# A two-layer transformer block on one core: operands of the first head group written and loaded ahead of attention, those of the other three during it

## The chip, the cores and the metric

The kernel runs on one core of one Trainium2 chip. The metric is the device time of one execution in microseconds (us). Several executions are timed, and the median is given; one further execution is profiled.

## What is computed

Two layers. Layer 0 takes x of 2048 tokens by 128 dimensions through a layernorm, causal attention with 16 query heads and 4 key-value heads of 8 dimensions each (so four head groups of four query heads) with a linear position bias, times the silu of a mixture of 16 experts in which each expert picks its 128 best tokens. Layer 1 is a layernorm, an RWKV recurrence, and a mixture of 8 experts of which each token picks two, with a shared expert.

```python
xn = layernorm(x)
q, k, v = xn @ Wq + bq, xn @ Wk + bk, xn @ Wv + bv          # 16 query heads, 4 key-value heads of 8
scores = einsum('bhgqd,bhkd->bhgqk', q, k) * scale + slopes * (key - query), causal
s = softmax(scores) @ v @ Wo + bo
logits = (rmsnorm(xn) * norm_weight) @ router_weight.T + router_bias
_, idx = top_k(logits.T, 128)                               # per expert, 16 experts
g = silu(sum over experts of gate * fc2(gelu(fc1(rmsnorm(xn)[idx]))) / sum of gates)
x = x + s * g
...
x = x + rwkv(layernorm(x)) * silu(top-2 mixture of 8 experts + shared expert)
```

## The kernel before

**Operands of attention.** The score of a query and a key is one bf16 matmul whose contraction rows hold more than the 8 dimensions of a head: 12 rows of bias (positions, slopes, the negative row maxima) and 48 rows of products (8 dimensions by 6 products), since q and k are each written as a sum of three bf16 parts. Row by row these operands stand in `q_stack` (four token chunks c of 512, eight head slots; the two heads of a slot at partitions 0 and 64) and in `k_stack` (four groups). The rows are a rearrangement over partitions, so they are written to DRAM and read back. SP issues all of it (L637 to L678): the four bias writes (L651), the bias reads (L655), and for each chunk six writes of q and k parts to `q_d` and `k_d` (L663, L665), a wait for their landing, and four reads of all groups at once (L672, L675). GpSimd writes the constant rows to `rows_d` and reads them to `k_stack` (L805, L819).

**First stage.** For each chunk of 512 tokens VectorE takes statistics (L1105, L1108), GpSimd the 1/sqrt (L780), VectorE normalises (L1113), TensorE transposes (L1527), ScalarE copies (L935), TensorE projects q and k (L1535, L1536), ScalarE adds the biases and writes q and k as float32 and as their first bf16 part (L944, L948), VectorE forms the second and third part (`parts`, L1143 to L1149). The float32 values and the parts have two buffers, so ScalarE waits before chunk 2 and 3 until the writes of chunk 0 and 1 have landed (`parts_out`). After the four chunks TensorE waits for the last copy and for the scaled router weights (L1168).

**Attention.** It goes by 16 chunks (group g, token chunk c), group 0 first with c = 0, 1, 2, 3. For each (query tile of 128, key chunk of 512, head) TensorE makes a score tile (L1629, a causal mask by L1633) and VectorE its row maximum (L1178), 640 in all, over three PSUM banks. When a chunk's maxima are known, `turn_max` transposes them (L1552), VectorE splits them into three bf16 parts (L1191 to L1194), and SP lays them into `q_stack` by six small DMAs (L711). Then the same scores are made transposed with the maximum taken off (L1648, L1652), ScalarE takes exponentials (L987, 640 in all), and TensorE multiplies by the values (L1663).

**The order.** `schedule()` writes one list of steps for all engines by a small model of them (`Engines`), and each engine runs its own steps of the list in that order. Between the maxima stand side steps on PSUM bank 6: four value blocks `v` (L1560), the router `route` (L1564), the segment steps of the per-expert top-k on VectorE (L1239 to L1243), its merge (L1255 to L1291), the token list on GpSimd (L874, L878) that is transposed (`token_of`, L1573), gathers (L892), then for each of 16 experts `take` (L1576), `hidden` (L1580), `y` (L1590) and a scatter (L899). SP has its own queue in the same order: `turn_max` n sends six rows (L711) and clears buffers of layer 1 for n from 1 to 5; `hidden` n loads fc1 of expert n + 2 (L693), `y` n loads fc2 of expert n + 2 (L696).

**GpSimd at the start** also clears `v_aug` after the bias reads (L821), writes zeros to `sums_d` (L847), multiplies the tokens for the routing table (L853, L855) and stores it (L859).

Of the kernel before, what the change touches and what calls it, by code (L numbers as in the profile page):

```python
# [17 lines left out]
T, D, P = 2048, 128, 128  # L18
TT = T // P
QC = 512  # L20
# [38 lines left out]
SIDE_WORK = {"v": ("vector", 1.2, 0.3), "route": ("vector", 2.6, 0.4), "routeT": ("scalar", 0.9, 0.6),  # L59
             "turn_max": ("vector", 0.22, 1.15), "turn_out": ("vector", 0.9, 0.6), "token_of": ("vector", 0.4, 0.2),  # L60
# [7 lines left out]
SIDE = ("v", "route", "turn_max", "turn_out", "routeT", "token_of", "take", "hidden", "y", "attnT", "s0", "xn1")  # L68


def columns(*sizes):
# [8 lines left out]
FIRST_COLS, FIRST_W = columns(("slope", 1), ("chunk_start", 1), ("bq", 1), ("bk", 1), ("Wq", D), ("Wk", KVH * DH))  # L80
REST_COLS, REST_W = columns(
    ("rwT", E0), ("nw_col", 1), ("hid_bias", (E0 + E1 + 1) * FT), ("Wv", KVH * DH), ("Wo", D), ("bv_rows", KVH * DH),
# [4 lines left out]
class Engines:  # L87
# [50 lines left out]
    def run(self, kind, n):  # L138
# [49 lines left out]
        else:  # L188
# [3 lines left out]
            if kind == "turn_max":  # L192
                self.sync = max(self.sync, self.side_free) + 3.6
                self.rows_in[n] = self.sync + 2.2
            elif kind == "route":
                self.logits = self.on_vector(0, 1.8)
            elif kind == "token_of":
                self.tokens = self.side_free + CAP / 8 + 4
            elif kind == "s0":
                self.normal[n] = self.on_vector(0, 2.6) + 1.2  # L200


def schedule():
# [9 lines left out]
    early = [("v", c) for c in range(NCH)] + [("route", 0), ("probs", 0), ("routeT", 0)]  # L213
# [14 lines left out]

    t = Engines(chunks, max_units, quads)
# [30 lines left out]
    while any(at[kind] < ends[kind] for kind in at) or finish or experts:  # L260
# [15 lines left out]
        if at["pv"] < len(quads):  # L276
# [38 lines left out]
def two_layers(nc, x_d, first_w_d, rest_w_d, fc1_d, fc2_d, fc2b_d, w1_d, w2_d, ws1_d, ws2_d, out_d):  # L315
# [9 lines left out]
    with ExitStack() as ctx:  # L325
# [6 lines left out]
        def scratch(name, shape, dt=F32):  # L332
# [5 lines left out]
        q_d = scratch("q_d", (NCH, PRODUCTS, D, QC), BF16)  # L338
# [26 lines left out]
        bk = first_w[0:KVH * DH, FIRST_COLS["bk"]]  # L365
        rw_raw, nw_col, hid_bias, Wv, Wo, bo_rows, nw_rows, rb_rows, gw, gb_rows, decay, first = (
            rest_w[:, REST_COLS[name]] for name in ("rwT", "nw_col", "hid_bias", "Wv", "Wo", "bo_rows", "nw_rows",
# [6 lines left out]
        rwT = sb("rwT", [D, E0])  # L374
# [59 lines left out]
        q_part = part(2048, 1536).bitcast(BF16).rearrange("p (i a t) -> p i a t", i=2, a=3)  # L434
        KD = KVH * DH
        k_f, k_rest = part(3584, 2, QC)[0:KD], part(4608, 2, QC)[0:KD]
        k_part = part(5632, 1536)[0:KD].bitcast(BF16).rearrange("p (i a t) -> p i a t", i=2, a=3)
# [3 lines left out]
        bias_rows = part(7168, 3072)[0:NB].bitcast(BF16).rearrange("p (r t) -> p r t", r=BIAS_ROWS)  # L441
        positions_f, pos_f, pos_rest = (part(10240 + QC * i, QC)[0:NB] for i in range(3))
# [88 lines left out]
        parts_out = [sem(f"parts_out{c}") for c in range(NCH)]  # L531
        slope_parts = sem("slope_parts")
# [9 lines left out]
        probs_ready = sem("probs_ready")  # L542
        const_rows_out = sem("const_rows_out")
# [4 lines left out]
        const_in = sem("const_in")  # L548
# [82 lines left out]
        CLEAR_ROWS = NT1 * P // 3  # L631
        HB, YB = (0, 1, 4), (2, 3, 5)
# [3 lines left out]
        def _(sp):  # L636
# [9 lines left out]

            sp.wait_ge(positions_ready, 1)
# [5 lines left out]
            for half in range(2):  # L653
                hs = slice(SLOTS * half, SLOTS * (half + 1))
                sp.dma_start(q_stack[HALF * half:HALF * half + BIAS_ROWS, :, :, :].rearrange("r c s t -> r c (s t)"),  # L655
                             bias_d[:, :, hs, :].rearrange("c r s t -> r c (s t)")).then_inc(bias_in, 16)

            for c in range(NCH):
                sp.wait_ge(parts_ready, c + 1)
                first = 0  # L660
                for n in (3, 2, 1):
                    ps = slice(first, first + n)
                    sp.dma_start(q_d[c, ps].rearrange("p x t -> x p t"), q_part[:, c % 2, 0:n, :]  # L663
                                 ).then_inc(parts_out[c], 16)
                    sp.dma_start(k_d[c, ps].rearrange("p x t -> x p t"),  # L665
                                 k_part[:, c % 2, 3 - n, :].unsqueeze(1).broadcast_to([KD, n, QC])
                                 ).then_inc(parts_out[c], 16)
                    first += n
                sp.wait_ge(parts_out[c], 96)
                for half in range(2):  # L670
                    rows = slice(HALF * half + BIAS_ROWS, HALF * half + KROWS)
                    sp.dma_start(q_stack[rows, c, :, :].rearrange("r s t -> r (s t)"),  # L672
                                 q_d[c].rearrange("p (d u s) t -> (p d) u (s t)", d=DH, u=2)[:, half, :]
                                 ).then_inc(stack_in[c], 16)
                    sp.dma_start(k_stack[rows, :, QC * c:QC * (c + 1)],  # L675
                                 k_d[c].rearrange("p (d g) t -> (p d) g t", g=KVH)).then_inc(stack_in[c], 16)
            sp.dma_start(ws1, ws1_d).then_inc(shared_in, 16)
            sp.dma_start(ws2, ws2_d.rearrange("(a p) d -> p a d", p=P)).then_inc(shared_in, 16)  # L678
# [23 lines left out]
            for kind, n, *more in order:  # L702
                if kind == "turn_max":
# [10 lines left out]
                    if 1 <= n < 6:  # L714
                        clear_for_layer1(n - 1)
# [1127 lines left out]
```

## Time and profile before

| | us |
|---|---|
| median of 3 runs | 811.76 (811.55 to 815.99) |
| the profiled execution's own time | 809.74 |
| its span, first to last instruction | 808.0 |
| busy: TensorE / VectorE / ScalarE / GpSimd | 676.2 / 602.2 / 452.6 / 206.0 |
| mean granted TensorE clock | 0.885 |

The span is what the profile's rows cover; the execution's own time is 1.74 us longer. A busy share over the whole span mixes stages with different limits. The rows below therefore belong to stretches: the first 60 us, the first maxima, and the stretch from 288 to 335 us, in which the experts of layer 0 begin.

### The profile page before, as it was taken

How to read it: one execution, taken by the hardware profiler on the slowest of the kernel's cores; microseconds unless marked ns; L12 is line 12 of the kernel's file. 1: busy time of each engine (PE TensorE's matmuls, PEld its weight loads, DVE VectorE, ACT ScalarE, POOL GpSimd, SP SyncE). 2: the span in 40 equal slices, each digit the busy share in tenths (PEclk: the TensorE clock that was granted, in tenths of full speed). 3: DMA queues.
4: the chain of work that ended last, by engine and by line, in shares of the span. 5: the costliest groups of instructions: out<-in, count | busy, mean ns of one | idle time of the engine just before them, and what ended most of it. 6: DMA issues, size and time to landing. Idle time of an engine off the chain costs nothing.

```text
span 808.0 us, 14598 instructions
## 1 busy us (share of the span) xinstructions
PE 676.2 (84%) x5094; PEld 352.3 (44%) x5094; DVE 602.2 (75%) x1353; ACT 452.6 (56%) x922; POOL 206.0 (25%) x211
## 2 busy tenths in 40 slices
PE   4409779899999969999999997999887898899970
PEld 1108224323232324455554442334334456799970
DVE  7534999999999967878787877778323796888715
ACT  4110005676767647766767675888673365387741
POOL 7900000000000057131222220000000187366770
PEclk9655558999999989999999998899998799699995
DMA  6998520101010100123231312000006011154435
GB/s 153 155 196 184 118 47 1 47 1 48 11 57 1 57 1 3 55 68 67 52 96 41 68 35 59 2 2 1 3 1 206 3 46 53 49 73 63 65 31 159
DMA packets 58946, 48.08 MB, mean 60 GB/s; under 512 B 5753, under 2 KB 52601, under 8 KB 58393
## 3 DMA queue, kind: packets, MB, share of 16 engines
q1 hardware_dynamic: 48122, 37.41, 18.9%
q0 software_dynamic: 10752, 9.73, 8.1%
q8 instruction: 42, 0.69, 0.4%
q14 instruction: 30, 0.25, 0.1%
HBM read 27.92 MB, written 19.00 MB: 58 GB/s over the span
## 4 chain that ended last, share of the span: by engine, by line
PE 48%; DVE 26%; DMA 10%; issue 7%; ACT 4%; POOL 3%; SPq 1%; ACTq 0%; POOLq 0%; DVEq 0%
DVE part_max L1178 14%; PE bank L1663 13%; PE bank L1648 8%; PE bank L1629 6%; DMA acc_d<-arena,add_to 4%; DMA k_d<-arena 3%; PE bank L1580 2%; PE bank L1652 2%; PE bank L1590 2%; PE bank L1762 2%; PE bank L1633 2%; PE bank L1722 2%; ACT arena L987 2%; DMA sums_d<-arena,token_of 2%; POOL acc_d L919 2%
## 5 line engine op out<-in xcount | busy, mean ns | idle before, releaser
L987 ACT ACTIVATE arena<-bank 128x512 f32<-128x512 f32 (+3 forms) x640 | 298.9, 539 | 187.7 <-PE bank L1652 109.5
L1178 DVE TENSOR_REDUCE part_max<-bank 128x1 f32<-128x512 f32 (+3 forms) x640 | 350.9, 602 | 45.3 <-PE bank L1633 21.2
L1629 PE MATMUL bank<-k_stack,q_stack 60*128 60x512 bf16 (+3 forms) x640 | 184.6, 381 | 42.3 <-DVE part_max L1178 21.6
L1648 PE MATMUL bank<-q_stack,k_stack 60*128 60x512 bf16 (+3 forms) x640 | 172.2, 358 | 4.0 <-ACT arena L987 2.6
L1663 PE MATMUL bank<-arena,v_aug 128*32 128x512 f32 (+3 forms) x1280 | 154.4, 555 | 6.3 <-ACT arena L987 5.9
L1629 PEld LDWEIGHTS bank<-k_stack,q_stack 60*128 60x128 bf16 x640 | 49.1, 95 | 157.8 <-DVE part_max L1178 119.9
L1648 PEld LDWEIGHTS bank<-q_stack,k_stack 60*128 60x128 bf16 x640 | 49.7, 95 | 70.4 <-ACT arena L987 59.0
L919 POOL DMA_INDIRECT acc_d<-arena,add_to x39 | 60.8, 1559 | 36.3 <-ACT arena L1067 27.2
L1633 PE MATMUL bank<-hide_q,ident_b 64*128 64x128 bf16 x512 | 68.9, 238 | 0.0
L1652 PE MATMUL bank<-hide_k,ident_b 64*128 64x128 bf16 x512 | 58.3, 222 | 0.0
L899 POOL DMA_INDIRECT sums_d<-arena,token_of x16 | 25.4, 1589 | 121.1 <-DVE arena L1310 107.2
L1633 PEld LDWEIGHTS bank<-hide_q,ident_b 64*128 64x128 bf16 x512 | 45.3, 104 | 16.2 <-issue 5.6
L1652 PEld LDWEIGHTS bank<-hide_k,ident_b 64*128 64x128 bf16 x512 | 40.5, 99 | 14.5 <-issue 1.4
L1762 PE MATMUL bank<-xnT 128*128 128x128 f32 x312 | 43.9, 286 | 2.7 <-ACT xnT L1052 2.3
L1663 PEld LDWEIGHTS bank<-arena,v_aug 128*32 128x32 f32 x1280 | 25.5, 109 | 42.9 <-ACT arena L987 22.4
L1748 PE MATMUL bank<-q_stack,arena 128*128 x312 | 43.0, 281 | 0.8 <-ACT arena L1079 0.6
L911 POOL DMA_INDIRECT rows_d<-xrow,slot_of x32 | 36.0, 1126 | 24.8 <-DVE slot_of L1396 15.4
L1489 DVE TENSOR_TENSOR arena<-bank,tile_bias 128x512 f32<-128x512 f32 x39 | 26.9, 689 | 20.7 <-PE bank L1762 14.7
L1762 PEld LDWEIGHTS bank<-xnT 128*128 128x128 f32 x312 | 39.5, 199 | 5.0 <-ACT xnT L1052 3.9
L1748 PEld LDWEIGHTS bank<-q_stack,arena 128*128 128x128 f32 x312 | 38.2, 193 | 1.6 <-issue 1.1
L779 POOL TENSOR_SCALAR var_eps<-mv 128x4 f32<-128x4 f32 x8 | 2.1, 268 | 137.9 <-DVE mv L1108 137.8
L868 POOL CAST routeT<-routeT 128x128 f32<-128x128 uint32 x1 | 0.3, 291 | 132.8 <-DVE routeT L1243 132.8
(269 smaller groups left out, 821.0 us busy)
## 6 DMA issues: line engine op xcount, KB each, us to landing
arena<-in_fc_dram SPq DMA_DIRECT2D x32, 256.0 KB, 2.9
q_stack<-q_d SPq DMA_DIRECT2D x8, 384.0 KB, 7.3
rows_d<-arena SPq DMA_DIRECT2D x3, 890.5 KB, 6.9
lay1b<-rows_d SPq DMA_DIRECT2D x13, 205.5 KB
acc_d<-zeros SPq DMA_DIRECT2D x2, 1088.0 KB, 5.9
q_stack<-in_w_dram SPq DMA_DIRECT2D x1, 2048.0 KB, 9.3
arena<-acc_d SPq DMA_DIRECT2D x8, 256.0 KB, 4.9
q_d<-arena SPq DMA_DIRECT2D x4, 384.0 KB, 7.7
```

The lines of the kernel that those rows point to most:

```text
L911: pool.indirect_dma_start(rows1_d, bass.IndirectOffsetOnAxis(ap=slot_of[:, n, t:t + 1], axis=0), xrow[:, t, :], None).then_inc(dispatched, 16)
L919: pool.indirect_dma_start(acc_d[j % 2], bass.IndirectOffsetOnAxis(ap=add_to[:, j:j + 1], axis=0), y_t[:, j % 4, :], None, compute_op=ALU.a ...
L987: act.activation(probsT[:, n % NP, lo:QC], bank[2 + n % 3][:, lo:QC], ACT.Exp).then_inc(probsT_ready, 1)
L1178: dve.reduce_max(part_max[:, k % 3, j % 2 * (G // 2) + j // 2, a, kc:kc + 1], bank[MAX_BANKS[n % 3]][:, 0:w], AX.X).then_inc(max_read, 1)
L1489: dve.tensor_tensor(hid_t[:, j % RG, :].rearrange("p (a t) -> p a t", a=FT), bank[HB[j % 3]][:, :].rearrange("p (a t) -> p a t", a=FT), ti ...
L1629: mm = pe.matmul(bank[MAX_BANKS[n % 3]][:, 0:w], q_stack[rows, c, slot, P * a:P * (a + 1)], k_stack[rows, g, QC * kc:QC * kc + w], start=T ...
L1633: mm = pe.matmul(bank[MAX_BANKS[n % 3]][:, w - P:w], ident_b[mask_rows, u, :], hide_q[mask_rows, u, :], start=False, stop=True, skip_group ...
L1648: mm = pe.matmul(bank[2 + n % 3][:, lo:QC], k_stack[rows, g, P * kt:P * (kt + 1)], q_stack[rows, c, slot, lo:QC], start=True, stop=True)
L1652: mm = pe.matmul(bank[2 + n % 3][:, lo:lo + P], ident_b[mask_rows, u, :], hide_k[mask_rows, u, :], start=False, stop=True, skip_group_chec ...
L1663: mm = pe.matmul(bank[5][BLK * j:BLK * (j + 1), lo:QC], v_aug[:, kt, g, :], probsT[:, (G * n + j) % NP, lo:QC], start=(kt == 0), stop=(kt ...
L1748: mm = pe.matmul(bank[YB[j % 3]][:, 0:D], hid_t[:, j % RG, P * a:P * (a + 1)], w[:, bass.ds(e, 1), a, :].rearrange("p o d -> p (o d)"), st ...
L1762: mm = pe.matmul(bank[HB[j % 3]][:, P * a:P * (a + 1)], w1_now[:, j % RG, P * a:P * (a + 1)], tileT[:, j % RG, :], start=True, stop=True)
```

## The change

The first stage is written anew.

- q is laid out by head group, and k is projected three times over, on 96 partitions, so that its parts can be written to `k_d` without repeating rows. `q_part` and `k_part` have a buffer for each of the four chunks (in `lay1b`), so that ScalarE waits for VectorE's parts and not for DMAs.
- For each chunk SP writes q of group 0 and the three blocks of k, waits for these four, loads group 0 alone (two DMAs of keys, six of queries), and writes q of the other groups. Bias rows and constant rows of group 0 are loaded first; the constant rows go by SP instead of GpSimd.
- The other groups are loaded during attention: `load_group(1)` after the rows of turn_max 0 (36 DMAs: bias, keys of groups 1 to 3, queries of group 1), `load_group(2)` and `load_group(3)` after those of turn_max 4 and 8 (24 DMAs each). The shared expert's weights come after turn_max 6. TensorE waits for a group's loads before its first score tile.
- Values and router logits are one product of 48 columns for each token tile, made in the first stage (two blocks of eight tiles). Logits, their copy for the top-k and their shift are done on VectorE before the first maximum. The steps `v` and `route` leave the list.
- GpSimd clears `v_aug` before the first 1/sqrt, and waits for group 1's loads before the zeros of `sums_d` and the routing products.
- In `schedule()` the last value product of a chunk waits for the turn_out of the chunk before the last.

```diff
-    early = [("v", c) for c in range(NCH)] + [("route", 0), ("probs", 0), ("routeT", 0)]
+    early = [("routeT", 0), ("probs", 0)]
...
-        if at["pv"] < len(quads):
+        if at["pv"] < len(quads) and (n_pv_end[at["pv"]] is None or at["turn_out"] >= n_pv_end[at["pv"]] - 1):
...
+            def load_queries(g, c, sem):
+                for half in range(2):
+                    at = HALF * half + BIAS_ROWS
+                    for n in (3, 2, 1):
+                        sp.dma_start(q_stack[at:at + DH * n, c, G // 2 * g:G // 2 * (g + 1), :].rearrange("r s t -> r (s t)"),
+                                     q_d[c, 0:n].rearrange("a (g u d s) t -> g u a d (s t)", g=KVH, u=2, d=DH)[g, half]
+                                     ).then_inc(sem, 16)
+                        at += DH * n
...
             for c in range(NCH):
                 sp.wait_ge(parts_ready, c + 1)
+                sp.dma_start(q_d[c, :, 0:PER_GROUP].rearrange("a x t -> x a t"), q_part[0:PER_GROUP, c, :, :]
+                             ).then_inc(parts_out[c], 16)
                 first = 0
                 for n in (3, 2, 1):
...
+                    sp.dma_start(k_d[c, first:first + n].rearrange("p x t -> (p x) t"), k_part[0:KD * n, c, 3 - n, :]
                                  ).then_inc(parts_out[c], 16)
                     first += n
...
+                sp.wait_ge(parts_out[c], 64)
+                load_keys(slice(0, 1), c, stack_in[c])
+                load_queries(0, c, stack_in[c])
+                sp.dma_start(q_d[c, :, PER_GROUP:D].rearrange("a x t -> x a t"), q_part[PER_GROUP:D, c, :, :]
+                             ).then_inc(parts_out[c], 16)
+
+            def load_group(g):
+                if g == 1:
+                    load_bias(slice(1, KVH), slice(G // 2, SLOTS), group_in[1])
+                    for c in range(NCH):
+                        sp.wait_ge(parts_out[c], 80)
+                        load_keys(slice(1, KVH), c, group_in[1])
+                for c in range(NCH):
+                    load_queries(g, c, group_in[g])
...
                     if 1 <= n < 6:
                         clear_for_layer1(n - 1)
+                    if n in (0, 4, 8):
+                        load_group(n // 4 + 1)
...
+            pool.wait_ge(group_in[1], GROUP_LOADS[1])
             pool.dma_start(sums_d.rearrange("(a p) w -> p a w", p=P),
...
                 if c >= 2:
-                    act.wait_ge(parts_out[c - 2], 96)
+                    act.wait_ge(parts_ready, c - 1)
```

How the lists move is seen at three places. On SP, the loads of chunk 0 in the first stage; before (`q_d` and `k_d` are the DRAM copies, `arena` holds the parts):

```order
L663 DMA q_d<-arena 128x3x512
L665 DMA k_d<-arena 32x3x512
L663 DMA q_d<-arena 128x2x512
L665 DMA k_d<-arena 32x2x512
L663 DMA q_d<-arena 128x512
L665 DMA k_d<-arena 32x512
L672 DMA q_stack<-q_d 48x4096
L675 DMA k_stack<-k_d 48x4x512
```

and now (`lay1b` holds the parts):

```order
L688 DMA q_d<-lay1b 32x3x512
L692 DMA k_d<-lay1b 96x512
L692 DMA k_d<-lay1b 64x512
L692 DMA k_d<-lay1b 32x512
L681 DMA k_stack<-k_d 48x512 x2
L673 DMA q_stack<-q_d 24x1x1024
L673 DMA q_stack<-q_d 16x1x1024
L673 DMA q_stack<-q_d 8x1024
```

The three query loads come a second time, for the other half of the partitions, and behind them L698 writes the other groups' q: a chunk now has 13 DMAs where it had ten, and each moves less.

On TensorE, the end of the first stage and the first score tiles; before (L1560 is a value block):

```order
L1535 MATMUL bank<-xnT,first_w 128x512
L1536 MATMUL bank<-xnT,first_w 32x512
L1629 MATMUL bank<-k_stack,q_stack 128x128
L1633 MATMUL bank<-hide_q,ident_b 128x128 x2
L1629 MATMUL bank<-k_stack,q_stack 128x128
L1633 MATMUL bank<-hide_q,ident_b 128x128 x2
L1629 MATMUL bank<-k_stack,q_stack 128x256
L1633 MATMUL bank<-hide_q,ident_b 128x128 x2
L1560 MATMUL bank<-rest_w,xnT 128x32 x4
L1629 MATMUL bank<-k_stack,q_stack 128x256
```

and now (L1571 is a block of values and logits, L1596 the transpose of the logits for the top-k):

```order
L1563 MATMUL bank<-xnT,first_w 128x512
L1564 MATMUL bank<-xnT,first_w 96x512
L1571 MATMUL bank<-rest_w,xnT 128x48 x8
L1658 MATMUL bank<-k_stack,q_stack 128x128
L1662 MATMUL bank<-hide_q,ident_b 128x128 x2
L1658 MATMUL bank<-k_stack,q_stack 128x128
L1662 MATMUL bank<-hide_q,ident_b 128x128 x2
L1658 MATMUL bank<-k_stack,q_stack 128x256
L1662 MATMUL bank<-hide_q,ident_b 128x128 x2
L1596 MATMUL bank<-ident,by_place 128x128 x2
L1658 MATMUL bank<-k_stack,q_stack 128x256
```

The value blocks and the router stand before the first score tile, and the top-k can begin after three tiles.

On SP again, at turn_max 8, where the experts begin; before (the last three of the eighteen rows' groups are turn_max 6, 7 and 8, and L693 is fc1 of experts 2, 3 and 4):

```order
L711 DMA q_stack<-max_part 1x8x128 x18
L693 DMA arena<-in_fc_dram 128x512 x3
L711 DMA q_stack<-max_part 1x8x128 x6
L693 DMA arena<-in_fc_dram 128x512
L696 DMA arena<-in_fc_dram 128x4x128 x4
```

and now, the end of the 24 query loads that follow turn_max 8 (the rows ahead of these are the same three shapes, seven times):

```order
L673 DMA q_stack<-q_d 24x1x1024
L673 DMA q_stack<-q_d 16x1x1024
L673 DMA q_stack<-q_d 8x1024
L723 DMA arena<-in_fc_dram 128x512 x3
L741 DMA q_stack<-max_part 1x8x128 x6
L723 DMA arena<-in_fc_dram 128x512
L726 DMA arena<-in_fc_dram 128x4x128 x4
```

The weights of expert 2 (the first L723) now stand behind 24 loads of group 3.

## Rows read from the trace of the kernel before

**Rows 1.** The chain of waits, in order of time: start us, us, what.

```profile
22.08 12.04 DMA k_d<-arena
...
40.01 13.32 DMA k_d<-arena
...
60.59 1.84 PE bank L1560 x8
...
72.24 6.95 PE bank L1564 x32
```

**Rows 2.** Busy time by stretch: engines, TensorE clock, DMA share, GB/s.

```profile
40.00:50.00 10.00, 0.97 (x2) 0.00 (x0) 3.06 (x6) 0.00 (x0) 1.21 (x1) 0.50 1.03 232
```

**Rows 3.** VectorE in order of time: start us, us, line, operation [idle before].

```profile
15.97 1.28 DVE L1143 TENSOR_TENSOR arena<-arena 128x512 f32<-128x512 f32 x2
...
18.07 1.28 DVE L1149 TENSOR_TENSOR arena<-arena 128x512 bf16<-128x512 f32 x2
...
36.63 4.27 DVE L1143 TENSOR_TENSOR arena<-arena 128x512 f32<-128x512 f32 x2 [9.45 <-ACT arena L948]
...
79.28 0.42 DVE L1216 TENSOR_TENSOR logits<-bank,rrms 128x256 f32<-128x256 f32 x1 [6.03 <-PE bank L1564]
...
84.94 0.42 DVE L1239 MAX8 routeT<-routeT 128x8 f32<-128x256 f32 x1
85.39 0.29 DVE L1178 TENSOR_REDUCE part_max<-bank 128x1 f32<-128x128 f32 x1
...
320.59 0.28 DVE L1194 TENSOR_TENSOR max_part<-max_rest,max_part 16x128 bf16<-16x128 f32 x1
```

**Rows 4.** Busy time of line L1178 (the maxima) by stretch.

```profile
59.00:85.39 26.39, 8.22 (x19) 0.50 0.86 175
85.39:123.00 37.61, 30.11 (x56) 0.50 0.28 69
```

**Rows 5.** TensorE in order of time.

```profile
8.81 1.16 PE L1527 MATMUL bank<-ident,xrow 128*128 128x128 f32 x4 [8.81 <-DVE xrow L1113]
...
134.47 0.38 PE L1648 MATMUL bank<-q_stack,k_stack 60*128 60x512 bf16 x1
...
299.81 0.25 PE L1573 MATMUL bank<-ident,routeT 16*128 16x16 f32 x1 [5.13 <-POOL routeT L878]
...
301.93 1.94 PE L1663 MATMUL bank<-arena,v_aug 128*32 128x512 f32 x8
...
324.85 0.33 PE L1576 MATMUL bank<-ident,arena 128*128 128x128 f32 x1
...
334.08 1.16 PE L1580 MATMUL bank<-arena 128*128 128x128 f32 x8
```

**Rows 6.** GpSimd in order of time.

```profile
20.83 1.82 POOL L821 MEMSET v_aug<- 128x2048 f32 x1
...
288.83 0.23 POOL L783 IOTA routeT<- 16x128 f32 x1 [70.17 <-DVE picked L1291]
```

**Rows 7.** ScalarE in order of time.

```profile
14.61 1.25 ACT L948 ACTIVATE arena<-bank,first_w 32x512 f32<-32x512 f32 x2 [0.52 <-PE bank L1536]
```

**Rows 8.** SP's DMA issues in order of time.

```profile
8.43 3.62 SPq L651 DMA_DIRECT2D bias_d<-arena  x4
...
15.03 0.70 SPq L655 DMA_DIRECT2D q_stack<-bias_d  x2
...
55.52 0.59 SPq L663 DMA_DIRECT2D q_d<-arena  x1
...
59.20 0.50 SPq L665 DMA_DIRECT2D k_d<-arena  x1
...
64.66 0.31 SPq L672 DMA_DIRECT2D q_stack<-q_d  x1
```

**Rows 9.** The max rows' DMAs on SP: ns min/median/max, first and last start.

```profile
L711 SPq DMA_DIRECT2D q_stack<-max_part x96: 634/635/987, 86.8 to 581.5; - x96
```

**Rows 10.** DMA issues of 300 to 350 us: KB each, median us to landing.

```profile
arena<-in_fc_dram SPq DMA_DIRECT2D x4, 256.0 KB, 2.7
```

More of the change, by code:

```diff
@@ L67 @@
 MAX_BANKS = (0, 1, 7)
-SIDE = ("v", "route", "turn_max", "turn_out", "routeT", "token_of", "take", "hidden", "y", "attnT", "s0", "xn1")
+SIDE = ("turn_max", "turn_out", "routeT", "token_of", "take", "hidden", "y", "attnT", "s0", "xn1")
 def columns(*sizes):
@@ L373, in two_layers @@
         bqs = sb("bqs", [D, 1])
-        rwT = sb("rwT", [D, E0])
+        Wv_rwT = rest_w[:, REST_COLS["Wv"].start:REST_COLS["rwT"].stop]
         ident = sb("ident", [P, P])
@@ L531, in two_layers @@
         parts_out = [sem(f"parts_out{c}") for c in range(NCH)]
+        group_in = [sem(f"group_in{g}") for g in range(KVH)]
+        values_logits_ps = sem("values_logits_ps")
+        values_logits_read = sem("values_logits_read")
         slope_parts = sem("slope_parts")
@@ L652, in _, with load_bias @@
             sp.wait_ge(bias_out, 16 * NCH)
[L653 to L656, printed above, removed]
+            def load_bias(of, slots, sem):
+                for half in range(2):
+                    hs = slice(SLOTS * half + slots.start, SLOTS * half + slots.stop)
+                    sp.dma_start(q_stack[HALF * half:HALF * half + BIAS_ROWS, :, slots, :].rearrange("r c s t -> r c (s t)"),
+                                 bias_d[:, :, hs, :].rearrange("c r s t -> r c (s t)")).then_inc(sem, 16)
+                    sp.dma_start(k_stack[HALF * half:HALF * half + BIAS_ROWS, of, :],
+                                 rows_d.unsqueeze(1).broadcast_to([BIAS_ROWS, of.stop - of.start, T])).then_inc(sem, 16)
@@ new lines, in load_queries @@
+            def load_queries(g, c, sem):
+                for half in range(2):
+                    at = HALF * half + BIAS_ROWS
[4 more added lines that the diff above has]
+                        at += DH * n
@@ L946, in take_qk @@
                 act.wait_ge(k_ps, c + 1)
-                for out in (k_f[:, c % 2, :], k_part[:, c % 2, 0, :]):
-                    last = act.activation(out, bank[4 + c % 2][0:KD, :], ACT.Identity, bias=bk[:, :])
+                for out in (k_f[:, c % 2, :], k_part[:, c, 0, :]):
+                    last = act.activation(out, bank[4 + c % 2][0:3 * KD, :], ACT.Identity, bias=bk[:, :])
                 last.then_inc(k_f_ready, 1)
@@ L1556, in side @@
                         mm = pe.transpose(out[:, P * a:P * (a + 1)], out_sb[:, n % 2, P * a:P * (a + 1)], ident[:, :])
-                if kind == "v":
-                    for a in range(TPC):
-                        t = TPC * n + a
-                        mm = pe.matmul(out[:, KD * a:KD * (a + 1)], xnT[:, P * t:P * (t + 1)], Wv[:, :],
-                                       start=True, stop=True)
-                elif kind == "route":
-                    for t in range(TT):
-                        mm = pe.matmul(out[:, E0 * t:E0 * (t + 1)], xnT[:, P * t:P * (t + 1)], rwT[:, :],
-                                       start=True, stop=True)
                 elif kind == "routeT":
```

211 lines of the change are left out of this document (105 added, 106 removed).

## The prediction

> **What bounds the kernel now.** I read the chain of waits first, from the left. It opens with two transfers: the last key write of chunk 0, 12.04 us, then that of chunk 1, 13.32 us [rows 1]. ScalarE may not overwrite its two operand buffers before these writes have landed, so TensorE's four projections come 13 us apart and attention begins only near 60 us. Between them the DMA engines are the busy thing: share 1.03 at 232 GB/s [rows 2]. Next the chain runs over TensorE at half clock: four value blocks at 1.84 us and 6.95 us of router products, laid between the first score tiles [rows 1]. VectorE idles for them: logits come at 79.28, and maximum 18 of 640 only at 85.39 [rows 3], though the 18 before it cost 8.2 us of VectorE (19 records, the last one cut) [rows 4]. From there VectorE does 56 maxima in 37.6 us, 30.1 us busy with them [rows 4]: VectorE sets the pace, 0.67 us each with its other work, until the experts begin. Then TensorE stands still once, 5.13 us, for the token list [rows 5]. So what the first stage saves is kept as long as nothing on SP's queue, which carries all loads, comes late.
>
> **The start.** Kept: statistics, normalisation, projections, the three bf16 parts. Gone: the wait on the writes. Moved ahead of attention: all value and router products, logits and their shift.
> VectorE's first parts start at 15.97 now [rows 3]. The clearing of v_aug, 1.82 us on GpSimd [rows 6], now stands ahead of the first 1/sqrt: 17.8. Parts take 15.97 to 19.35, 3.4 us [rows 3], so to 21.2, the router scale to 21.4. TensorE then does eight value-and-router products, 3.7 us by twice 1.84 [rows 1], to 25.1. One chunk's loop from first transpose to last copy out of PSUM took 8.81 to 15.86, 7.05 us, with matmuls at their long duration [rows 5, 7]. Chunk 2: 32.1. TensorE is free for chunk 3 when the last copies (1.25) begin: 37.9. Its parts end at 41.3; values and logits of the second half and four more small steps, six like the 0.42 of the logits row [rows 3], less as some are smaller, end VectorE's first stage at 43.5. Without any wait its own work would end near 37; with the 4 us that one contended parts step lost (4.27 for 1.28) [rows 3], at 47. I take 43.5.
> SP for chunk 0: after 21.2, four writes at 0.6 us (six took 55.52 to 59.70; I take a bit less, they are smaller), landing 3.0 us after the last, as the bias writes did (12.05 to 15.03; the dear end is 4.96, 59.70 to 64.66) [rows 8], eight loads, two at 0.6 and six small ones at 0.675, the pitch of the max-row DMAs (0.635 and a gap) [rows 9]: 5.25. Loaded near 35, before VectorE is free. With the write of the other three groups (0.6) a chunk costs SP 11.25 us: later chunks land near 46, 57 and 69, and are wanted at 55, 76 and 110.
> Then 18 maxima 8.2 us, the softmax sum 1.1 (three steps of up to 0.42), and four top-k steps at 0.44 where before had done one [rows 3]: maximum 18 at 54.6 instead of 85.39. That is 30.8 us, and 1.3 us of top-k done ahead: **32.1 us saved**.
>
> **Max rows behind the bulk load.** The first exponential of chunk 1 ran at 134.47 [rows 5], so it is wanted at 103.7. Its rows are DMAs of turn_max 1. SP: 21.2, four chunks 45, four expert weights 2.4, six rows of turn_max 0 4.05, then load_group(1): 12 loads at 0.6 and 24 at 0.675, 23.4. That is 96; six rows and a landing of 3: 103.2. Queued behind are only the clears of later buffers; who waits is TensorE, in order, and with it VectorE and ScalarE. On the edge: +1.5, from 0 to +9 (a landing of 4.96 five times).
>
> **Other loads on GpSimd.** The routing products of GpSimd now wait for group 1 and fall beside the maxima. One such product made two VectorE subtractions take 4.27 us instead of 1.28 [rows 3], so two products cost at most 6.0; I take +1. [...]
>
> **Token list and expert weights.** The order gives the top-k eight maxima earlier: between its last step and the token transpose stand 17 maxima, before 10. GpSimd's list needs 288.83 to 299.81, 11.0 us [rows 5, 6]; 17 maxima at 0.7 take 11.9: the 5.13 us wait goes. What is late next: the gather. Token transpose to first take, 299.81 to 324.85, is a DMA chain of 25.0 us [rows 5] now holding 36 maxima, not 38; so TensorE waits at the take. And load_group(3) stands behind turn_max 8's rows and ahead of the weights of expert 2. turn_max 8 finished at 320.87 [rows 3], 21.1 after the token transpose; 20.7 now. Six rows 4.05, 24 query loads 16.2, the weight issue 0.5 and landing 2.7 [rows 10]: 44.2. TensorE wants them at 25.0 plus 17 maxima at 0.77 (324.85 to 334.08 held 12): 38.1. It stands 6.1 us, and in its queue behind that all scores and values. From the top-k's end: 11.9 + 44.2 = 56.1, less 5.6 for the eight maxima that stand before that point now, 50.5; before, 288.83 to 334.08 is 45.3, plus two maxima 1.4. **Cost +3.8**. Bounds: -2.3 (loads at 0.3 us each, no wait) to +9 (0.9 each). After the 5.13 us stop one block of eight value products took 1.94 us [rows 5], the long duration of a half clock; two shorter stops instead of one cost perhaps +1.5 (0 to 3).
> load_group(2) follows turn_max 4, with over 30 us until the next rows: nothing. From expert 3 on both orders are alike, and the rest moves as a block.
>
> **Sum.** -32.1 + 1.5 + 1 + 3.8 + 1.5 = -24.3. The profiled execution took 809.74 (808.0 of span and 1.74 around it): 785.4. The median of the runs, 811.76, stands 2.0 above it; what differs there is not in the trace, and I predict 785.5.
>
> **Rivals.**
> *No weight stall.* If the query loads, tiny as they are, issue at 0.3 us as the shortest read did [rows 8], neither the first exponential of chunk 1 nor expert 2 waits: -24.3, less 1.5, less 6.1 of wait and 1.5 of clock, is -33.4, so 776. Against it: the 0.635 of the only other loads with eight rows [rows 9].
> *Few engines.* The query loads read 3, 2 or 1 blocks of 8 rows. If only as many DMA engines carry them as divide both sides' first dimension, the lowest engine takes 34 KB of each half-chunk, 272 KB of a group. At 232 GB/s over 16 engines, 14.5 each [rows 2], that is 18.8 us for 16.2 of issue; with bias and keys of group 1, 416 KB, 28.7 for 23.4. The rows come 5.3 late, the weights 2.6: 793. The Trainium skill, page "DMA: Bandwidth & Descriptors", section "Why a DMA increments its semaphore by 16 and not by 1", states that rule (the largest number up to 16 dividing both); the trace of before has no such load, so no run here shows it.
> *Slower: SP's landings stay slow.* If each chunk's writes land as chunk 0's did, 12.04 us [rows 1], the chunk cycle is 20.3, SP is 36 us later, and the rows for chunk 1's first exponential land at 139 instead of 103.7: all of the lead and the later cost remain, 785.4 + 34 = 819. It decides from a landing of about 9.5 us. Against: those writes moved 960 KB against a full DMA share, the new ones 288 KB, and chunk 2's took 4.96.
> *It does not start earlier.* If VectorE's chain took as long as to 60, 16.5 us of the start would be lost: 802. Against it: no part of that chain waits for a DMA any more.
>
> **Chances.** Forecast 0.64; no stall 0.12; few engines 0.10; late start 0.06; slow landing 0.08. The forecast's own range is 778 to 795. Taking in the first two rivals and most of the late start, while leaving out 819, I give 774 to 807. Faster by over 1% (below 803.6; a measurement of this kernel tells about 1% from no change): 0.64 + 0.12 + 0.10 and part of the late start, 0.87. Within 1%: 0.07. Slower by over 1%: 0.06.
>
> **What would show it.** First score matmul near 40 and first maximum near 43 us; logits done before it; the chain without key writes; first exponential near 92; a TensorE stop of some 6 us at the hidden product of expert 2, behind 24 query loads on SP; no stop at the token transpose. Wrong if TensorE stops for tens of us at the first exponential of chunk 1, or if SP needs more than 0.86 us a DMA: each 0.1 us more costs 13 us.

## The result, and the profile after

The median is 787.57 us (783.70 to 789.59, 4 runs) against 811.85 (811.55 to 815.99, 4 runs), a ratio of 0.967 with a 95% interval of 0.964 to 0.971: 24.3 us faster. The profiled execution took 785.93, its span is 784.2 (808.0 before) and its mean granted clock 0.896.

The first stage. The chain of waits, in order of time (start us, us, what), no longer holds a write of keys; [rows 1] had two of 12.04 and 13.32:

```profile
20.76 3.65 PE bank L1571 x16
25.97 2.07 PE bank L1563 x2
28.05 1.72 PE bank L1564 x2
35.34 1.30 DVE arena L1160 x2
43.36 1.64 DVE part_max L1227 x4
```

The stretch of [rows 2] has the DMA engines at a third of their time, and VectorE (the third busy time) almost full:

```profile
40.00:50.00 10.00, 8.25 (x43) 3.38 (x43) 9.62 (x27) 0.69 (x2) 0.00 (x0) 0.50 0.36 100
```

VectorE in order of time, against [rows 3]: first parts, logits, first maxima, and maximum 18 (the first is number 0), which is the third of the row at 50.66:

```profile
17.19 1.25 DVE L1160 TENSOR_TENSOR arena<-arena,lay1b 128x512 f32<-128x512 f32 x2
...
27.69 0.28 DVE L1184 TENSOR_TENSOR logits<-bank,rrms 128x128 f32<-128x128 f32 x1
...
40.77 0.81 DVE L1227 TENSOR_REDUCE part_max<-bank 128x1 f32<-128x128 f32 x3
...
50.66 1.49 DVE L1227 TENSOR_REDUCE part_max<-bank 128x1 f32<-128x512 f32 x3
```

Its idle time between the first parts and the first maximum is 5.2 us in all (2.26, 2.15 and 0.79). SP's issues against [rows 8]: writes of chunk 0, its loads from 23.75 on, the next chunk from 28.91; then group 1's queries, the rows of chunk 1, and, at the experts, group 3 ahead of the weights of expert 2:

```profile
20.59 0.31 SPq L688 DMA_DIRECT2D q_d<-lay1b  x1
20.94 1.65 SPq L692 DMA_DIRECT2D k_d<-lay1b  x3
23.75 0.77 SPq L681 DMA_DIRECT2D k_stack<-k_d  x2
24.57 3.92 SPq L673 DMA_DIRECT2D q_stack<-q_d  x6
28.53 0.33 SPq L698 DMA_DIRECT2D q_d<-lay1b  x1
28.91 0.45 SPq L688 DMA_DIRECT2D q_d<-lay1b  x1
...
67.24 17.11 SPq L673 DMA_DIRECT2D q_stack<-q_d  x24
84.40 4.02 SPq L741 DMA_DIRECT2D q_stack<-max_part  x6
...
285.95 15.39 SPq L673 DMA_DIRECT2D q_stack<-q_d  x24
301.38 6.00 SPq L723 DMA_DIRECT2D arena<-in_fc_dram  x3
```

TensorE at the experts, against [rows 5]: the token transpose, the first take, and the hidden product of expert 2, each with its idle time and what ended it:

```profile
261.43 0.20 PE L1600 MATMUL bank<-ident,routeT 16*128 16x16 f32 x1 [1.25 <-POOL routeT L908]
...
286.39 0.30 PE L1603 MATMUL bank<-ident,arena 128*128 128x128 f32 x1 [2.48 <-DMA arena<-table_d,token_of]
...
304.98 2.04 PE L1607 MATMUL bank<-arena 128*128 128x128 f32 x8 [5.22 <-DMA arena<-in_fc_dram]
```

One stop of 5.13 us became three, of 1.25, 2.48 and 5.22. What the clock did behind them shows in three stretches (start and end, us; busy time of TensorE, its weight loads, VectorE, ScalarE and GpSimd; granted clock, DMA share, GB/s):

```profile
300.00:310.00 10.00, 5.02 (x26) 2.62 (x28) 2.65 (x5) 1.88 (x4) 0.00 (x0) 0.69 0.34 96
310.00:320.00 10.00, 9.74 (x109) 5.07 (x108) 8.13 (x18) 5.91 (x14) 0.00 (x0) 0.97 0.01 1
320.00:330.00 10.00, 8.50 (x63) 5.82 (x57) 4.96 (x14) 6.76 (x11) 2.63 (x2) 0.71 0.30 68
```

Since both kernels do the same 640 maxima, the start of maximum n, counted along VectorE's maxima in each trace, tells where time was won and lost:

| maximum | 0 | 18 | 160 | 280 | 344 | 364 | 400 | 639 |
|---|---|---|---|---|---|---|---|---|
| before, us | 60.20 | 85.39 | 185.66 | 272.79 | 323.38 | 338.39 | 369.70 | 575.41 |
| after, us | 40.77 | 51.87 | 152.38 | 240.50 | 283.99 | 310.78 | 344.81 | 549.92 |
| lead, us | 19.4 | 33.5 | 33.3 | 32.3 | 39.4 | 27.6 | 24.9 | 25.5 |

The start wins 33.5 us; that lead stands to the experts, and there some 7.4 are lost again (between 280 and 364 the steps stand at other places in the two orders, so the ends, 32.3 and 24.9, are compared). Behind the last maximum, where attention ends and layer 1 follows, the span is 1.7 longer than before; over all executions profiled for this document that stretch took 232.4 to 237.4 us (232.6 before, 234.3 now), so nothing is read from the 1.7.

### The profile page after: what moved, and what is told of

Its sections match the earlier page's. It is cut to its first block, busy times and chain, and to the rows that moved or that the text cites. A ratio compares the mean times of both kernels' runs of the same rounds, so it can differ in the third digit from the quotient of the medians.

```text
span 784.2 us, 14628 instructions
## 1 busy us (share of the span) xinstructions
PE 671.0 (86%) x5062; PEld 349.1 (45%) x5062; DVE 596.3 (76%) x1352; ACT 452.8 (58%) x922; POOL 205.2 (26%) x208
## 4 chain that ended last, share of the span: by engine, by line
PE 47%; DVE 26%; DMA 8%; issue 7%; ACT 5%; POOL 3%; SPq 2%; ACTq 0%; POOLq 0%; DVEq 0%
DVE part_max L1227 14%; PE bank L1692 13%; PE bank L1677 8%; PE bank L1658 6%; DMA acc_d<-arena,add_to 5%; PE bank L1607 2%; ACT arena L1015 2%; PE bank L1791 2%; PE bank L1681 2%; PE bank L1751 2%; PE bank L1617 2%; SPq L673 2%; DMA sums_d<-arena,token_of 2%; PE bank L1740 2%; PE bank L1662 1%
## 5 line engine op out<-in xcount | busy, mean ns | idle before, releaser
L1227 DVE TENSOR_REDUCE part_max<-bank 128x1 f32<-128x512 f32 (+3 forms) x640 | 350.3, 603 | 49.8 <-PE bank L1658 26.7
L1658 PE MATMUL bank<-k_stack,q_stack 60*128 60x512 bf16 (+3 forms) x640 | 186.6, 382 | 24.6 <-DVE part_max L1227 22.3
L1677 PE MATMUL bank<-q_stack,k_stack 60*128 60x512 bf16 (+3 forms) x640 | 175.8, 359 | 4.7 <-ACT arena L1015 3.3
L1692 PE MATMUL bank<-arena,v_aug 128*32 128x512 f32 (+3 forms) x1280 | 156.1, 561 | 5.2 <-ACT arena L1015 5.0
L1662 PE MATMUL bank<-hide_q,ident_b 64*128 64x128 bf16 x512 | 71.2, 235 | 0.0
L1077 ACT ACTIVATE xnT<-q_stack 128x512 f32 x39 | 24.5, 629 | 17.1 <-PE bank L1742 11.3
```

What stands on the lines that cost most here:

```text
L1227: dve.reduce_max(part_max[:, k % 3, j % 2 * (G // 2) + j // 2, a, kc:kc + 1], bank[MAX_BANKS[n % 3]][:, 0:w], AX.X).then_inc(max_read, 1)
L1658: mm = pe.matmul(bank[MAX_BANKS[n % 3]][:, 0:w], q_stack[rows, c, slot, P * a:P * (a + 1)], k_stack[rows, g, QC * kc:QC * kc + w], start=T ...
L1662: mm = pe.matmul(bank[MAX_BANKS[n % 3]][:, w - P:w], ident_b[mask_rows, u, :], hide_q[mask_rows, u, :], start=False, stop=True, skip_group ...
L1677: mm = pe.matmul(bank[2 + n % 3][:, lo:QC], k_stack[rows, g, P * kt:P * (kt + 1)], q_stack[rows, c, slot, lo:QC], start=True, stop=True)
L1692: mm = pe.matmul(bank[5][BLK * j:BLK * (j + 1), lo:QC], v_aug[:, kt, g, :], probsT[:, (G * n + j) % NP, lo:QC], start=(kt == 0), stop=(kt ...
```

## The experiments

**Group 3's loads out of the way.**

```diff
-                    if n in (0, 4, 8):
-                        load_group(n // 4 + 1)
+                    if n in (0, 4, 5):
+                        load_group({0: 1, 4: 2, 5: 3}[n])
```

> The changed kernel with one edit: group 3's 24 query loads follow the rows of turn_max 5 instead of those of turn_max 8. Queue theory (the weights of expert 2 came late only because they stood behind these loads on SP): the 5.22 us stop of TensorE at the hidden product of expert 2 is gone, the half-clock stretch of 6.8 us behind it too (some 2 us); the loads end before turn_max 6's rows and delay nothing. Median 780.5, from 778 to 783, against 787.57. Landing theory (weights of 256 KB land late there whatever stands ahead, since the gathers use the same DMA engines): the stop stays above 3 us and the median within 2 of 787.57. Given-back theory (the experts' chain ends at the same point because sums and scatters set it): the stop goes, but the maxima after number 560 come no more than 2 us earlier, median 785 to 788.

Median 778.73 us (776.82 to 782.34, 7 runs), ratio to before 0.956 (0.953 to 0.959). TensorE in order of time: the take still waits, the hidden product of expert 2, the second row, does not.

```profile
285.77 0.45 PE L1603 MATMUL bank<-ident,arena 128*128 128x128 f32 x1 [2.31 <-DMA arena<-table_d,token_of]
...
300.12 1.16 PE L1607 MATMUL bank<-arena 128*128 128x128 f32 x8
```

On SP the loads run from 239.70 to 256.62, ahead of turn_max 6's rows at 258.71, and the weights are issued at 290.24. The lead at maximum 400 is 33.6 instead of 24.9. The queue theory holds; the landing theory and the given-back theory fall. The 8.8 us between the medians are more than the stop: half-clock work behind it goes too (granted clock 1.00 from 296 to 315 us, where the changed kernel has 0.69 between 300 and 310). By maximum 639, 2.8 of the lead are given back in this execution, whose own time, 782.34, is 3.6 above the median; in the repeat of this edit further down, profiled at 774.54, the lead is 35.6 at maximum 400 and 36.5 at 639.

**ScalarE's wait put back.**

```diff
-                    act.wait_ge(parts_ready, c - 1)
+                    act.wait_ge(parts_out[c - 2], 80)
```

> The changed kernel with one wait put back: before chunks 2 and 3 ScalarE waits until all five writes of chunk 0 and 1 have landed, as it did before the change, though the buffers are still four. By the traced times the last write of chunk 0 is issued at 28.53 and that of chunk 1 at 37.23; with the 1.2 us that the four writes ahead of them took to land, ScalarE's copies of chunk 2 start near 30.1 (28.16 without) and those of chunk 3 near 38.8 (32.83 without): first maximum 46 to 47 instead of 40.77, median 793.5, from 791 to 796. Size theory (the wait cost 13 us a chunk before the change because those writes were large): the same 6 us here and no more. Rival, landing theory (a write of parts lands 12 to 13 us after its issue, whatever it holds): first maximum later than 55, median over 800. Rival, no matter (VectorE's chain sets the start): within 2 us of 787.57.

Median 794.56 us (790.11 to 798.71, 4 runs), 7.0 more than the changed kernel; first maximum at 47.73. ScalarE's copies of chunk 2 and 3:

```profile
31.57 0.69 ACT L974 ACTIVATE arena<-bank,bqs 128x512 f32<-128x512 f32 x1 [7.29 <-DMA q_d<-lay1b]
...
39.79 0.69 ACT L974 ACTIVATE arena<-bank,bqs 128x512 f32<-128x512 f32 x1 [5.32 <-DMA q_d<-lay1b]
```

The write issued from 28.53 to 28.86 released it at 31.57, 2.7 us later, not 12. So with small writes the wait is worth 7 us, for the 6 that the size theory gave, and the landing theory falls. Size alone does not make the 13 us of the kernel before, though: there the six writes of chunks 2 and 3, 960 KB as in chunks 0 and 1, landed 5.0 us after their last issue (59.70 to 64.66 and 72.01 to 76.99).

**Four buffers in the kernel before.** Before's parts put in `lay1b`, four of each; before chunk 2 and 3:

```diff
-                    act.wait_ge(parts_out[c - 2], 96)
+                    act.wait_ge(parts_ready, c - 1)
```

> The kernel before the change with one edit: the three bf16 parts have a buffer for each chunk, so ScalarE waits before chunk 2 and 3 for VectorE's parts and no longer for the writes; layout, writes, loads and order stay as they were. Wait theory (the lead comes from ScalarE's wait on the writes): the first maximum comes near 46 instead of 60.20, held there by VectorE's parts, and maximum 20 near 73 instead of 86.87, so 14 us of the 33 us lead; median 798, from 795 to 802. Write theory (the large writes themselves hold the start: chunk 0's land at 34.1 and chunk 1's 13.3 us later whatever ScalarE does, and a full DMA share slows the landing of the loads): first maximum not before 52, median 804 to 812.

Median 809.41 us (807.06 to 813.71, 10 runs) against 813.35, ratio 0.996 (0.993 to 0.999). The first maximum came at 46.46 as the wait theory says, but maximum 20 at 81.07, only 5.8 early. Both theories miss: the wait theory maximum 20 and the median, the write theory the first maximum (not before 52), though the median lies in its range. VectorE stood at the router's softmax:

```profile
46.46 0.85 DVE L1178 TENSOR_REDUCE part_max<-bank 128x1 f32<-128x128 f32 x3 [1.65 <-PE bank L1633]
...
76.04 0.42 DVE L1228 TENSOR_REDUCE row_sum<-probs 128x16 f32<-128x256 f32 x1 [8.49 <-ACT probs L997]
```

ScalarE had a second wait on the same writes, for all four chunks ahead of its first exponential; SP's loads of chunk 3, which wait for its writes too, start at 75.39. Hence the next run.

**No wait on the writes in the kernel before.** The edit above, and:

```diff
-            for c in range(NCH):
-                act.wait_ge(parts_out[c], 96)
+            act.wait_ge(parts_ready, NCH)
             act.wait_ge(bias_out, 16 * NCH)
```

> The kernel before the change with four buffers for the parts and without ScalarE's second wait on the writes as well: it also waited for all four chunks' writes before its first exponential, that of the router, which in the run with four buffers alone kept VectorE waiting 8.49 us for the router's row sums until 76.04. Two-waits theory (both waits stood on the same late writes, and with the first gone the second took its place): first maximum near 46.5 as with four buffers alone, maximum 20 at 72.6 (81.07 less 8.5), 14.3 us before the 86.87 of the kernel before, and 14 us at the end: median 799, from 796 to 802, against 813.35. Load theory (the writes and loads of all four groups still fill SP and the DMA engines until 77, so what is gained at the start is lost at chunk 1's scores or at the first max rows): maximum 20 near 73 but maximum 80 later than 116, median 804 or more.

Median 801.97 us (800.79 to 802.68, 4 runs) against 813.25, ratio 0.986 (0.980 to 0.991). First maximum 47.89, maximum 20 at 74.56: a lead of 12.3, of which 11.4 are left at maximum 160. VectorE waits for the softmax no more, but still 6.03 us for the logits, the wait of [rows 3]:

```profile
66.97 0.42 DVE L1215 TENSOR_TENSOR logits<-bank,rrms 128x256 f32<-128x256 f32 x1 [6.03 <-PE bank L1563]
...
69.53 0.42 DVE L1227 TENSOR_REDUCE row_sum<-probs 128x16 f32<-128x256 f32 x1 [0.56 <-ACT probs L996]
```

The two-waits theory holds, at the dear end of its range: the two waits carry 11 to 12 us. The other 21 of the 33, by difference, come from what the change does besides; of that, only the place of the values and logits was tried by itself, in the next run.

**Values and logits between the tiles.** In the changed kernel both blocks of L1571 stand behind the third score tile, and on VectorE the values, logits and shift with them:

```diff
+    order[3:3] = [("values", 0), ("values", 1)]
...
-                if c % 2 == 1:
-                    pe.wait_ge(rwT_ready, 1)
...
+                if kind == "values":
```

> The changed kernel with the two blocks of value and router products, and the logits with them, put back behind the third score tile, as one product of 48 columns as now. Form theory (what cost 13.6 us between maximum 0 and maximum 20 before was 48 product records at half clock in separate value and router products with their own turns of PSUM): the two blocks take 3.7 us each at half clock, part of it hidden, and the first stage ends some 3 us earlier without them: maximum 20 at 56 to 58 instead of 53.84, median 790, from 788 to 793. Place theory (any such product between the first score tiles stops VectorE for as long as before): maximum 20 at 65 or later, median 799 or more. Rival, free: within 1 us of 787.57.

Median 786.25 us (785.21 to 792.47, 5 runs): no difference from the changed kernel that these runs show. Its profiled execution took 792.47, 6.2 above the median; the start can still be read. TensorE's first score tile comes 3.4 us earlier (31.96 instead of 35.34) and VectorE's first maximum 5.5 (35.29 instead of 40.77); VectorE then waits 3.84 for the second block:

```profile
35.29 0.81 DVE L1229 TENSOR_REDUCE part_max<-bank 128x1 f32<-128x128 f32 x3
...
40.46 0.42 DVE L1183 TENSOR_TENSOR v_aug<-bank,rest_w 128x256 f32<-128x256 f32 x1 [3.84 <-PE bank L1645]
```

Maximum 20 starts at 55.50, 1.7 later than in the changed kernel, where the place theory asked for 65 or later: it falls. The form theory's numbers were not met either (56 to 58 for maximum 20, a median of 788 to 793); the median stands nearest the rival's, no difference. From the first maximum to number 20 it took 26.7 us before, 26.7 without the waits on the writes too, 20.2 here and 13.1 in the changed kernel. The single product of 48 columns takes 6.9 of TensorE here (3.28 and 3.65 in its trace), where four value blocks and the router took 14.3 (four times 1.84 and 6.95, [rows 1]); in the first stage it delays the first maximum by 5.5 instead. So the place, net, wins no more than 1.7. That the form wins some 6.5 us (26.7 less 20.2) is an estimate: the two kernels differ in more than the form.

**Group 2 ahead of chunk 1's rows.**

```diff
-                    if n in (0, 4, 8):
-                        load_group(n // 4 + 1)
+                    if n == 0:
+                        load_group(1)
+                        load_group(2)
+                    if n == 8:
+                        load_group(3)
```

> The changed kernel with load_group(2) sent directly behind load_group(1), after the rows of turn_max 0, instead of behind those of turn_max 4: 24 more DMAs, 17 us by their traced issue, ahead of the max rows of chunk 1. In the trace of the changed kernel these rows are issued from 84.40 to 88.42 and the exponential that needs them runs at 101.73. Slack theory (rows landing some 2 us after their issue have 11 us to spare): they land at 107.5, TensorE stands some 5.5 us at the first exponential of chunk 1, and the end is later by that: median 793, from 791 to 795. Edge theory (the prediction: the rows are just in time, so every us on SP ahead of them counts): 15 to 17 us, median 802 to 805. Rival, absorbed (VectorE's backlog of score tiles hides it): less than 1.5 us.

Median 797.89 us (795.48 to 798.72, 4 runs), 10.3 more than the changed kernel. SP, then TensorE at the first exponential of chunk 1:

```profile
67.30 32.74 SPq L673 DMA_DIRECT2D q_stack<-q_d  x48
100.09 6.33 SPq L741 DMA_DIRECT2D q_stack<-max_part  x6
```

```profile
110.39 0.61 PE L1680 MATMUL bank<-q_stack,k_stack 60*128 60x512 bf16 x1 [9.04 <-DMA q_stack<-max_part]
```

The last row was issued at 106.42, 18.0 later than in the changed kernel (88.42), and TensorE stopped 9.04. So the rows had some 9 us to spare in the changed kernel if they land there as long after their issue as here, and more if sooner; no trace shows that landing. Neither number expected was met. Two things made it dearer than the slack theory had it: six rows took 6.33 to issue, not 4.02, and released TensorE 4.0 after the last issue, not 2. The delay had also moved the rows onto a transfer of GpSimd's, 1,024 KB of the routing table issued at 99.54 (at 99.49 in the changed kernel, behind the rows): the DMA engines' share while the rows were issued was 0.81, and 0.16 in the changed kernel. Whether this transfer or the longer queue slowed the rows was not tried. The edge theory, the prediction's own, falls.

**Three planner costs and group 3 early.** The planner put the take and the sums too early, since its costs for what lies ahead of them are below the traced ones; the loads as in the first experiment, and:

```diff
-                self.selected += 6
+                self.selected += 11
...
-            self.sums = self.sync = max(self.scattered, self.sync) + 4
+            self.sums = self.sync = max(self.scattered, self.sync) + 8
...
-                self.tokens = self.side_free + CAP / 8 + 4
+                self.tokens = self.side_free + CAP / 8 + 6.5
```

> Group 3's loads after turn_max 5, and three costs of the planner set to what the traces show: the GpSimd list after the top-k 11 us instead of 6, the gather after the token transpose 22.5 instead of 20, the sums after the last scatter 8 instead of 4. The order then has take 0 behind 349 maxima instead of 345 and the division by the sums behind 566 instead of 544. If the stop at the first take (2.31 us with group 3 early) and the one at the sums (TensorE 3.30 us idle in the changed kernel, with 10 us of half clock behind) each cost what their rows show, it gains 4 to 5 us on the run with group 3 early: median 774, from 771 to 777. Rival, given back (the experts' later chain is late at the end of attention instead, where ScalarE and the last expert wait): 778 to 783, no better than group 3 early alone at 778.73.

Median 768.92 us (767.27 to 770.80, 6 runs), ratio 0.945 (0.941 to 0.949): better than both kernels, and 9.8 under group 3 early alone, twice what was expected; by the ratios, 0.956 and 0.945, which allow for what the kernel before took beside each, it is 9.

**The planner's costs alone**, with group 3's loads left behind turn_max 8.

> The changed kernel with the three planner costs of the combined run alone; group 3's loads stay behind turn_max 8's rows, ahead of the weights of expert 2. The order now puts eight more maxima ahead of the hidden product of expert 2 (370 instead of 362), some 5.6 us at 0.7 each, against a stop of 5.22. Cover theory (the stop at expert 2 is only the difference between the weights' landing and the work ahead of that product; more work ahead hides it as well as an earlier load): a stop of 0 to 3 us is left and the median is 769 to 773, little above the 768.92 of the combined run. Separate theory (the loads' place is worth its 8.8 us whatever the order): 776 to 779.

Median 777.93 us (773.74 to 779.99, 6 runs). With eight more maxima ahead of it, TensorE still stops at expert 2:

```profile
303.62 2.04 PE L1607 MATMUL bank<-arena 128*128 128x128 f32 x8 [4.25 <-DMA arena<-in_fc_dram]
```

Ratio 0.958 (0.954 to 0.961), against 0.945 (0.941 to 0.949) for the combined run: the cover theory falls. The place of the loads is worth 9 to 10 us in this order as well, as it was in the old one.

**The sums' cost alone, with group 3 early.**

> Group 3's loads after turn_max 5, and of the planner's three costs the sums' alone (8 instead of 4): the division by the sums comes behind 548 maxima instead of 544, everything ahead of it stays. Sums theory (most of the 9.8 us between 778.73 and 768.92 is the stop at the sums and the half clock behind it): 771 to 774. Take theory (most of it is the experts' later takes: the stop at the first take, 2.31 us, and its half clock, and the eight maxima between the experts' products): 776 to 779.

Median 768.96 us (768.37 to 774.81, 6 runs) against 810.87, ratio 0.949 (0.946 to 0.953). That speaks for the sums theory; but the planner, with this cost, also laid out all that follows anew. So the division alone was moved, in the order of group 3 early, and both older kernels ran again beside it on one chip.

```diff
+    for late in (("f0", 0), ("silu0", 0)):
+        at_ = order.index(late)
+        nth = [i for i in range(at_, len(order)) if order[i][0] == "max"][3]
+        order.insert(nth + 1, late)
+        order.pop(at_)
```

> Group 3's loads after turn_max 5, and the planner's order of that kernel with two steps moved by hand: the division by the sums and the gate's function after it stand four maxima later, where the run with the sums' cost had them; everything behind keeps its order. Stop theory (what the sums' cost won is the stop of VectorE and TensorE at the sums): this run is within 2 us of the run with the sums' cost, repeated beside it, and 4 or more under group 3 early, repeated beside it. Order theory (it is the new order of the last hundred score tiles): within 2 us of group 3 early, and 4 or more above the run with the sums' cost.

> Group 3's loads after turn_max 5 once more, for a comparison on one chip: ratio to before near the 0.956 of its first run, from 0.953 to 0.959.

> Group 3's loads after turn_max 5 with the planner's sums cost, once more on the same chip as the two others: ratio to before near the 0.949 of its first run, from 0.946 to 0.953.

| | median, us | ratio to before (815.31) | 95% interval |
|---|---|---|---|
| division moved | 773.07 | 0.950 | 0.946 to 0.954 |
| group 3 early | 775.26 | 0.954 | 0.949 to 0.959 |
| with the sums' cost | 773.83 | 0.952 | 0.947 to 0.956 |

The three lie within 2.2 us and their intervals overlap: neither the stop nor the order theory is shown. The moved division did take away VectorE's stop at the sums (2.46 in group 3 early's repeat), while TensorE still waited 2.50 beside it (3.01 there). The sums' cost is worth less than its first comparison said. The combined run (0.941 to 0.949) is shown to be faster than the changed kernel (0.964 to 0.971) and stands below group 3 early; to which of its three costs it owes that stays open.

## Why the prediction was right, and where its steps were not

The prediction, 785.5 us, stands 2.1 below the measured 787.57, and its sum of -24.3 is the difference of the medians; the profiled spans differ by 23.8. Its mechanism held in the main: the start wins, the lead stands to the experts, and there group 3's loads on SP cost a part of it again. That the sum came so close is luck, by two errors against each other: the lead at the experts was 2.7 us more than its terms gave, and the experts' stretch cost 2.1 more.

- **The start** (-32.1 predicted). Measured 33.5 at maximum 18. First maximum 40.77 for "near 43", maximum 18 at 51.87 for 54.6, with the four top-k steps ahead of it done as foreseen. First parts began at 17.19 for 17.8, the first value products ended at 24.41 for 25.1, chunk 2's copies at 31.05 for 32.1, and chunk 3's parts at 38.75 for 41.3, as its projections ran at the upper clock (1.12 and 1.02 us, against 2.07 and 1.91 for chunk 2). The first score product came at 35.34 for "near 40", the first exponential at 90.89 for "near 92".
- **SP in the first stage** was sized too dear: 8.7 us a chunk (28.91 to 37.61) for 11.25. The four writes released the loads 1.16 us after their last issue (22.59 to 23.75; 1.23 to 1.53 in the other chunks), where 3.0 had been taken from the bias writes.
- **Max rows behind the bulk load** (+1.5, "on the edge"). This step failed. The rows were issued by 88.42, not 100, as SP's chunks were shorter, and the delayed run put the slack at some 9 us. With it falls the sentence that each 0.1 us more of an SP DMA costs 13 us, since the first 9 us of delay in these rows cost nothing.
- **GpSimd's products** (+1). Measured nothing. The products ran from 91.29 to 95.49 and from 95.57 to 99.18. VectorE by line and shape, first from 91.2 to 99.2, then from 60 to 89 (busy us, mean ns, idle before): a maximum of 512 columns takes 686 ns beside the products and 683 ahead of them.

```profile
L1227 DVE TENSOR_REDUCE part_max<-bank 128x1 f32<-128x512 f32 x8 | 5.2, 686 | 1.4 <-PE bank L1662 1.4
...
L1227 DVE TENSOR_REDUCE part_max<-bank 128x1 f32<-128x512 f32 x32 | 20.3, 683 | 0.3
```

  By the rule of the Trainium skill, page "SBUF — State Buffer", section "Who interferes with whom", that reductions never contend, the term would have been near 0, and the trace agrees: 686 and 683 ns.
- **Together** these predicted a lead of 29.6 us at the experts; it was 32.3, 2.7 more. Of the 1.2 missing from 33.5, 0.9 went between maxima 190 and 220 (174 to 195 us), at a granted clock of 1.00 and ahead of load_group(2) at 205.35: VectorE has 3.6 us of other work there, 2.6 before, as the top-k's steps stand at other places.
- **Token list and expert weights** (+3.8 and +1.5 of clock). The place and the mechanism were right: from the list's start to the hidden product of expert 2 took 250.37 to 304.98, 54.6 us for 56.1, the stop there 5.22 for 6.1, and the wait at the token transpose fell from 5.13 to 1.25, where none was foreseen; the take's stop of 2.48 was foreseen without a size. The stretch cost 7.4 for 5.3. The clock term was mis-sized: from maximum 364 to 400 another 2.7 us of lead went, mostly at half clock (0.71 between 320 and 330, where the trace of before shows 1.00 between 335 and 355), though the longest stop there, 1.47 us, stands in both traces.
- **The rivals.** *No weight stall* asked for loads at 0.3 us; they took 0.64 to 0.71 (15.39 and 17.11 for 24). *Few engines* asked for weights 2.6 us late; they released TensorE 3.6 after their issue (301.38 to 304.98), 0.9 more than the 2.7 of [rows 10]. How many engines carried a load no run here shows. *Slow landings* did not happen: the four writes of a chunk landed 1.16 to 1.53 us after their last issue. Nor did *a late start*: the first maximum came at 40.77.

## What to carry to other kernels

When a bulk load is moved into a phase, look for what stands behind it on the same queue: 24 small loads ahead of one weight load cost 9 us here, and eight more score tiles ahead of the waiting product did not hide them. Taking away one wait on a transfer wins little while another engine step waits for the same transfer (4 us for one of two waits, 11 for both). A predicted total that comes out right says little about its terms: count the same work unit in both traces and compare the lead step by step.

## What the runs showed of the hardware

- A write's landing was not one number. From the end of the last issue it took 1.16 to 1.53 us for four writes of 288 KB together, 2.5 and 2.7 for one of 288 KB, 3.0 for the bias writes, and in the kernel before, for six of 960 KB, 11.6 and 12.7 in chunks 0 and 1 but 5.0 in chunks 2 and 3.
- Six max rows took 4.02 us to issue at a DMA share of 0.16, and 6.33 at 0.81, behind 48 query loads and beside 1,024 KB of GpSimd's; which of the two slowed them is open.
- The granted clock fell to its lower level behind a TensorE stop of 1.47 us in two traces (the changed kernel, and group 3 early with 0.66 between 315 and 320) and stayed at the upper one behind the same stop in two others (the kernel before, and group 3 early's repeat).
